# The first stage of an eight-core transformer kernel: packed inputs, a query weight in four loads, and values repeated by matmuls

## The edit

The host lays out x, the context (transposed), and the weights of queries, keys, values and output in the order of the on-chip tiles, with the key weight doubled, and joins the five small constants in one array. x goes first on SyncE's queue, the query weight follows in four loads, each with a semaphore of its own, and the context, the key and value weights, the constants and the repeat matrices go on ScalarE's queue. GpSimd computes the low parts of context and weights, ahead of its layer norm work. TensorE runs 10 matmuls on a tile of ones first, then the keys, the values once, and two matmuls with 0/1 matrices that repeat the values over the partitions; the nine transfers are gone, and GpSimd lays out the values before the pipeline starts. The transposes of x, their copies and the queries of pair 0 go by sequence and not by column half, with 6 further transposes as filler behind each. In the diff, lines of the semaphore tables and of renamed tiles are left out.

```diff
 def prologue(nc, d, st, m):
...
     BK = B * SK
...
-        w_raw = m.sb("w_raw", [P, DC, 2 * DK0])
-        wk, wv = m.split("wk", [P, DC, P]), m.split("wv", [P, DC, DK0])
-        ctx_in = m.sb("ctx_in", [SK, B, D])
-        ctxT_ps = [banks.ps(f"ctxT_ps{c}") for c in range(DC)]
-        key_ps = banks.ps("key_ps")
+        w_raw = m.sb("w_raw", [P, DC, 3 * DK0])
+        wkv0 = m.split("wkv0", [P, DC, 3 * DK0])
+        v_once, v_copied = m.sb("v_once", [P, B, DK0]), m.sem("v_copied")
+        ctx_in = m.sb("ctx_in", [P, DC, BK])
+        warm_ps = [banks.ps(f"spare_ps{i}") for i in range(3)][2]
+        val_ps, key_ps, once_ps = banks.ps("val_ps"), banks.ps("key_ps"), banks.ps("once_ps")
...
         @block.sync
         def _(sp):
-            sp.dma_start(ctx_in[:, :, :], d["ctx"].rearrange("b k e -> k b e")).then_inc(ctx_read, 16)
-            sp.dma_start(st.ident[:, :], d["ident"]).then_inc(ident_in, 16)
             for b in range(B):
-                sp.dma_start(st.x[:, b, :, :], d["x"][b].rearrange("(q p) e -> p q e", p=P)).then_inc(st.x_in[b], 16)
-            load_raw(sp, d, st, ("L0_xattn_W_q", "L0_xattn_W_o"), (st.wq_in, st.wo_in))
-            sp.dma_start(st.head_mask0[:, :], d["head_mask0"]).then_inc(st.const_in, 16)
-            sp.dma_start(st.head_mask1[:, :], d["head_mask1"]).then_inc(st.const_in, 16)
-            sp.dma_start(st.tail_mask[:, :], d["tail_mask"]).then_inc(st.const_in, 16)
+                sp.dma_start(st.x[:, b, :, :], d["x"][:, b, :, :]).then_inc(st.x_in[b], 16)
+            size = DC * H * DK0 // st.wq_pieces
+            for i in range(st.wq_pieces):
+                sp.dma_start(st.raw[:, i * size:(i + 1) * size], d["wq0"][:, i * size:(i + 1) * size]).then_inc(st.wq_in[i], 16)
+            sp.dma_start(st.raw[:, DC * H * DK0:2 * DC * H * DK0], d["wo0"]).then_inc(st.wo_in, 16)
...
             pool.memset(st.minus_half[:, :], -0.5).then_inc(st.half_ready, 1)
             pool.memset(st.half[:, :], 0.5).then_inc(st.half_ready, 1)
-            pool.memset(st.ones[:, :], 1.0).then_inc(st.half_ready, 1)
+            pool.memset(st.keys0[:, :, :, :], 0.0).then_inc(keys_zero, 1)
+            pool.wait_ge(ctxT_hi, 1)
+            nc.gpsimd.tensor_tensor(st.ctxT[1][:, :, :], ctx_in[:, :, :], fp32_of(st.ctxT[0][:, :, :]), ALU.subtract).then_inc(ctxT_lo, 1)
+            pool.wait_ge(w_hi, 1)
+            nc.gpsimd.tensor_tensor(wkv0[1][:, :, :], w_raw[:, :, :], fp32_of(wkv0[0][:, :, :]), ALU.subtract).then_inc(w_lo, 1)
             for f in range(B):
                 ln.inverse_deviation(pool, f)
+            pool.wait_ge(st.const_in, 32)
+            for b in range(B):
+                for part in range(2):
+                    pool.wait_ge((v_hi, v_lo)[part], 2)
+                    nc.gpsimd.tensor_tensor(st.vmain0[b][part][:, :].rearrange("p (h e) -> p h e", h=2),
+                                            fp32_of(v_one[0][part][:, b, :]).unsqueeze(1).to_broadcast([P, 2, DK0]),
+                                            st.head_mask0[:, :].unsqueeze(2).to_broadcast([P, 2, DK0]), ALU.mult).then_inc(st.vals_ready, 1)
+                    nc.gpsimd.tensor_tensor(st.vtail0[b][part][0:TAILS, :, :].rearrange("p j (h e) -> p (j h) e", e=DK0),
+                                            fp32_of(v_one[1][part][0:TAILS, b, :]).unsqueeze(1).to_broadcast([TAILS, 8, DK0]),
+                                            st.tail_mask[0:TAILS, 0:8].unsqueeze(2).to_broadcast([TAILS, 8, DK0]), ALU.mult).then_inc(st.vals_ready, 1)
         @block.tensor
         def _(pe):
-            pe.wait_ge(ident_in, 16)
-            pe.wait_ge(ctx_read, 16)
-            for c in range(DC):
-                for b in range(B):
-                    last = nc.tensor.transpose(ctxT_ps[c][:, b * SK:(b + 1) * SK], ctx_in[0:SK, b, c * P:(c + 1) * P],
-                                               st.ident[0:SK, 0:SK])
-                last.then_inc(ctxT_psum, 1)
-            stay_warm(nc, st, key_ps, 22)
-            pe.wait_ge(ctxT_lo, DC)
-            pe.wait_ge(wk_ready, 1)
+            pe.wait_ge(st.half_ready, 1)
+            for _ in range(10):
+                nc.tensor.matmul(warm_ps[:, 0:P], st.ones[:, :], st.ones[:, :], start=True, stop=True)
+            pe.wait_ge(ctxT_lo, 1)
+            pe.wait_ge(w_lo, 1)
             for n, (c, (a, b)) in enumerate((c, ab) for c in range(DC) for ab in PASSES):
-                last = nc.tensor.matmul(key_ps[:, 0:BK], wk[a][:, c, :], st.ctxT[b][:, c, :], start=n == 0, stop=n == 5)
+                last = nc.tensor.matmul(key_ps[:, 0:BK], wkv0[a][:, c, 0:2 * DK0], st.ctxT[b][:, c, :], start=n == 0, stop=n == 5)
             last.then_inc(key_psum, 1)
+            for b in range(B):
+                for n, (c, (x, y)) in enumerate((c, ab) for c in range(DC) for ab in PASSES):
+                    last = nc.tensor.matmul(once_ps[0:SK, b * DK0:(b + 1) * DK0], st.ctxT[x][:, c, b * SK:(b + 1) * SK],
+                                            wkv0[y][:, c, 2 * DK0:], start=n == 0, stop=n == 5)
+            last.then_inc(once_psum, 1)
+            pe.wait_ge(v_copied, 1)
+            pe.wait_ge(st.const_in, 32)
+            for k, repeat in enumerate((st.repeat_main, st.repeat_tail)):
+                last = nc.tensor.matmul(val_ps[0:rows[k], k * B * DK0:(k + 1) * B * DK0], repeat[0:SK, :], v_once[0:SK, :, :],
+                                        start=True, stop=True)
+            last.then_inc(val_psum, 1)
         @block.scalar
         def _(act):
-            for i, name in enumerate(("L0_xattn_W_k", "L0_xattn_W_v")):
-                act.dma_start(w_raw[:, :, i * DK0:(i + 1) * DK0], d[name].rearrange("(c p) n -> p c n", p=P)).then_inc(w_in, 16)
-            for c in range(DC):
-                act.wait_ge(ctxT_psum, c + 1)
-                nc.scalar.copy(st.ctxT[0][:, c, :], ctxT_ps[c][:, 0:BK]).then_inc(ctxT_hi, 1)
-            act.wait_ge(w_in, 32)
-            for out, lo in ((wk[0][:, :, 0:DK0], 0), (wk[0][:, :, DK0:P], 0), (wv[0][:, :, :], DK0)):
-                nc.scalar.copy(out, w_raw[:, :, lo:lo + DK0]).then_inc(w_hi, 1)
+            act.dma_start(ctx_in[:, :, :], d["ctxT"]).then_inc(ctx_read, 16)
+            act.dma_start(w_raw[:, :, :], d["wkv0"]).then_inc(w_in, 16)
+            act.dma_start(st.consts[:, :], d["consts"]).then_inc(st.const_in, 16)
+            act.dma_start(st.repeats[:, :], d["repeats"]).then_inc(st.const_in, 16)
+            act.wait_ge(ctx_read, 16)
+            nc.scalar.copy(st.ctxT[0][:, :, :], ctx_in[:, :, :]).then_inc(ctxT_hi, 1)
+            act.wait_ge(w_in, 16)
+            nc.scalar.copy(wkv0[0][:, :, :], w_raw[:, :, :]).then_inc(w_hi, 1)
+            act.wait_ge(key_psum, 1)
+            act.wait_ge(keys_zero, 1)
+            for h in range(2):
+                half = slice(h * DK0, (h + 1) * DK0)
+                nc.scalar.copy(st.keys0[half, :, h, :], key_ps[half, 0:BK].rearrange("p (b k) -> p b k", b=B)).then_inc(st.keys_ready, 1)
+            act.wait_ge(once_psum, 1)
+            nc.scalar.copy(v_once[0:SK, :, :], once_ps[0:SK, 0:B * DK0].rearrange("p (b n) -> p b n", b=B)).then_inc(v_copied, 1)
+            act.wait_ge(val_psum, 1)
+            for k in range(2):
+                nc.scalar.copy(v_one[k][0][0:rows[k], :, :],
+                               val_ps[0:rows[k], k * B * DK0:(k + 1) * B * DK0].rearrange("p (b n) -> p b n", b=B)).then_inc(v_hi, 1)
         @block.vector
         def _(dve):
-            ln.statistics(dve, 0, 0, st.x_in[0], 16)
-            for c in range(DC):
-                dve.wait_ge(ctxT_hi, c + 1)
-                nc.vector.tensor_tensor(st.ctxT[1][:, c, :], ctxT_ps[c][:, 0:BK], fp32_of(st.ctxT[0][:, c, :]),
-                                        ALU.subtract).then_inc(ctxT_lo, 1)
-            ln.statistics(dve, 1, 0, st.x_in[1], 16)
-            dve.wait_ge(w_hi, 2)
-            for h in range(2):
-                part = wk[1][:, :, h * DK0:(h + 1) * DK0]
-                last = nc.vector.tensor_tensor(part, w_raw[:, :, 0:DK0], fp32_of(wk[0][:, :, h * DK0:(h + 1) * DK0]), ALU.subtract)
-            last.then_inc(wk_ready, 1)
-            ln.normalise(dve, 0)
-            dve.wait_ge(w_hi, 3)
-            nc.vector.tensor_tensor(wv[1][:, :, :], w_raw[:, :, DK0:], fp32_of(wv[0][:, :, :]), ALU.subtract).then_inc(wv_ready, 1)
-            ln.normalise(dve, 1)
-            dve.wait_ge(key_psum, 1)
-            nc.vector.tensor_copy(st.key0[:, :, :], key_ps[:, 0:BK].rearrange("p (b k) -> p b k", b=B)).then_inc(st.key0_done, 1)
+            for b in range(B):
+                ln.statistics(dve, b, 0, st.x_in[b], 16)
+            for b in range(B):
+                ln.normalise(dve, b)
+            dve.wait_ge(v_hi, 2)
+            for k in range(2):
+                nc.vector.tensor_tensor(v_one[k][1][0:rows[k], :, :],
+                                        val_ps[0:rows[k], k * B * DK0:(k + 1) * B * DK0].rearrange("p (b n) -> p b n", b=B),
```

(161 more changed lines are left out.)

48 lines of the change are left out of this document (6 added, 42 removed).

## The program it belongs to

```python
# x: (16, 256, 256), ctx: (16, 77, 256)
q = (layernorm(x) @ W_q).reshape(B, Sq, 16, 64).transpose(0, 2, 1, 3)   # W_q: (256, 1024)
k = ctx @ W_k                                                           # W_k: (256, 64)
v = ctx @ W_v                                                           # W_v: (256, 64)
scores = jnp.einsum('bhqd,bkd->bhqk', q, k) / 8.0
attn = softmax(jnp.where(tril(Sq, Sk), scores, -1e9))
x = x + jnp.einsum('bhqk,bkd->bhqd', attn, v).transpose(0, 2, 1, 3).reshape(B, Sq, 1024) @ W_o
x = x + ffn0(layernorm(x))
x = x + attention1(layernorm(x), ctx)      # 16 heads of 16 columns, with a relative bias
x = x + mixture(x)                         # 16 experts of 16 slots
```

## Where the time went without the edit

| what | before |
|---|---|
| time, median of 3 runs | 181.73 us (181.23 to 182.51) |
| profiled execution, span of the slowest core | 180.8 us |
| spans of the 8 cores | 176.5 to 180.8 us |
| TensorE matmuls busy | 154.2 us (85%) |
| VectorE busy | 129.8 us (72%) |
| ScalarE busy | 93.7 us (52%) |
| GpSimd busy | 82.7 us (46%) |
| chain of waits, whole span | PE 39%, DVE 25%, ACT 15%, issue 6%, POOL 6%, DMA 6% |
| query weight, 1024 KB in one transfer, issue to landing | 10.0 us |
| small head masks (1 KB and 4 KB), issue to landing | 11.1 and 8.7 us |

### One profiled run, no edit

One profiled execution on the slowest core, in us unless ns is written; L12 is line 12 of the kernel. 1 busy time (PEld: TensorE's weight loads), 2 busy tenths in 40 slices (PEclk: granted clock), 3 DMA queues, 4 the chain that ended last, 5 costly groups with the idle time before them and its releaser, 6 DMA issues.

```text
span 180.8 us, 3214 instructions; the slowest of 8 cores (176.5 to 180.8 us)
## 1 busy us (share of the span) xinstructions
PE 154.2 (85%) x1109; PEld 134.7 (75%) x1109; DVE 129.8 (72%) x268; ACT 93.7 (52%) x269; POOL 82.7 (46%) x140
## 2 busy tenths in 40 slices
PE   0986999998999999995299989877999899888892
PEld 0964767777799999984189878776989689766661
DVE  0376379999874299898986986857799849777143
ACT  2224488899952783544044330228899724357610
POOL 1221088997450000687759942774598623500000
PEclk9998799999999999999969999969999999999999
DMA  4894040000930000511112000974200000000003
GB/s 121 202 297 121 8 126 0 4 2 0 306 161 0 4 0 0 152 44 33 33 30 51 4 0 3 214 179 125 68 0 0 4 0 0 0 7 0 0 4 116
DMA packets 13238, 10.93 MB, mean 60 GB/s; under 512 B 6795, under 2 KB 11989, under 8 KB 13093
## 3 DMA queue, kind: packets, MB, share of 16 engines
q1 hardware_dynamic: 12677, 10.59, 20.8%
q10 hardware_dynamic: 544, 0.13, 0.3%
HBM read 9.42 MB, written 0.52 MB: 55 GB/s over the span
## 4 chain that ended last, share of the span: by engine, by line
PE 39%; DVE 25%; ACT 15%; issue 6%; POOL 6%; DMA 6%; SPq 1%; DVEq 0%; ACTq 0%; POOLq 0%
ACT att_ex L1394 6%; DMA all_raw<-in_L_xattn_W_q 6%; PE att_p_bank L489 4%; PE ffn_o_bank L1713 3%; DVE ffn_hT_lo L1821 3%; DVE ffn_hT_hi L1819 3%; ACT att_ex L556 3%; POOL att_prob L741 2%; PE att_s_bank L435 2%; ACT moe_ex L934 2%; DVE all_xn L257 2%; DVE ffn_w_w_lo L618 2%; PE att_o_bank L473 2%; PE att_o_bank L1343 2%; PE att_o_bank L475 2%
## 5 line engine op out<-in xcount | busy, mean ns | idle before, releaser
L245 POOL TENSOR_SCALAR all_var_eps<-all_mean_var 128x2 f32<-128x2 f32 x8 | 2.1, 267 | 41.4 <-DVE all_mean_var L240 41.2
L741 POOL TENSOR_TENSOR att_prob<-att_ex,att_rinv 128x256 f32<-128x256 f32 x16 | 11.4, 714 | 11.0 <-DVE att_rinv L641 10.9
L556 ACT ACTIVATE att_ex<-att_s_bank,att_mx 128x77 f32<-128x77 f32 x64 | 14.7, 350 | 1.5 <-DVE att_mx L630 1.5
L1757 ACT ACTIVATE ffn_hid<-ffn_h_bank,ffn_b 128x512 f32<-128x512 f32 x8 | 5.5, 688 | 16.4 <-PE ffn_h_bank L1699 10.2
L1556 POOL TENSOR_TENSOR att_prob<-att_ex,att_rinv 128x256 f32<-128x256 f32 x16 | 9.9, 619 | 7.8 <-DVE att_rinv L1468 7.8
L1713 PE MATMUL ffn_o_bank<-ffn_w_w_hi,ffn_hT_hi 128*128 128x256 f32 x32 | 9.4, 294 | 4.4 <-DVE ffn_hT_lo L1821 4.4
L435 PE MATMUL att_s_bank<-att_keys,att_qT 128*128 128x154 f32 x64 | 11.7, 307 | 0.0
L236 DVE BATCH_NORM_STATS2 all_stats<-all_x 128x6 f32<-128x256 f32 x16 | 6.0, 418 | 7.5 <-DMA all_x<-in_x 7.4
L1821 DVE TENSOR_TENSOR ffn_hT_lo<-ffn_hid,ffn_hT_hi 128x512 fp32r<-128x512 f32 x8 | 10.9, 1359 | 0.3
L1713 PEld LDWEIGHTS ffn_o_bank<-ffn_w_w_hi,ffn_hT_hi 128*128 128x128 f32 x32 | 6.3, 197 | 5.2 <-DVE ffn_hT_lo L1821 5.0
L635 DVE TENSOR_REDUCE att_rsum<-att_ex 128x4 f32<-128x308 f32 x16 | 7.6, 474 | 3.4 <-ACT att_ex L556 3.4
(11 more groups left out here) (386 smaller groups left out, 585.6 us busy)
## 6 DMA issues: line engine op xcount, KB each, us to landing
all_raw<-in_L_ffn_w SPq DMA_DIRECT2D x3, 1024.0 KB, 7.9
all_raw<-in_L_xattn_W_q SPq DMA_DIRECT2D x1, 1024.0 KB, 10.0
all_raw<-in_L_xattn_W_o SPq DMA_DIRECT2D x1, 1024.0 KB, 12.2
all_raw<-in_L_ffn_w SPq DMA_DIRECT2D x2, 512.0 KB
all_x<-in_x SPq DMA_DIRECT2D x2, 256.0 KB, 5.8
all_xn<-in_L_xattn_w_kv SPq DMA_DIRECT2D x1, 512.0 KB, 4.6
out<-moe_y SPq DMA_DIRECT2D x4, 128.0 KB, 1.8
all_mu_raw<-in_L_ffn_mu SPq DMA_DIRECT2D x1, 256.0 KB, 6.0
```

What stands on the lines that cost most here:

```text
L556: last = nc.scalar.activation(ex[n % RING][:, r, :], s_bank[n % 2][:, r * SK:(r + 1) * SK], ACT.Exp, bias=mx[n % 2][:, r:r + 1])
L741: nc.gpsimd.tensor_tensor(main, e[:, :, :, 0:MAIN], w.to_broadcast([P, NC, 2, MAIN]), ALU.mult).then_inc(p_ready, 1)
```

## Forecast, written ahead of the run

The prediction took the first stage as bound by the query weight. Savings of 2.9 us (earlier queries), 0.5 us (clock) and 0.6 us (GpSimd) sum to 4.0 us off 181.73 us, giving 177.7 us, range 175.3 to 180.4 us.

## Measured

Slower: a run takes 1.6% more time than it did.

The kernel became slower: 185.51 us (median of 4 executions, 185.12 to 185.70) against 182.12 us for the kernel before on the same chip (181.23 to 183.67). The ratio is 1.0161, with a 95% interval of 1.0084 to 1.0238.

A forecast was written before the change was run, and what follows sets the result against it.

The forecast's parts named there:

- X is first on its queue, so its statistics start near 4.6 us: First stage, loading of x: with x first on its queue, its statistics should start near 4.6 us, against 6.63 us before.
- The query weight is off the path: First stage: the query weight's 1 MB transfer ended the wait at 12.57 us; its first quarter should now land near 8 us.
- The transposes of x start at about 9.7 us, the queries near 12.4 us: First stage, TensorE's order: transposes of x behind keys, values and repeats at about 9.7 us; first queries 2.9 us earlier.
- Half of the 1.1 us of the low clock is saved: First queries, slowed by the clock drop after TensorE's idle stretch: half of the 1.1 us cost is saved, 0.5 us.
- 0.6 us for GpSimd's freed time: Attention loop: GpSimd loses the value layout, 1.00 us of it on the chain; 0.6 us credited, as ScalarE limits next.
- The strongest way to the other side: First stage: repeat matrices land near 12 us and hold x's transposes while the clock falls; queries about 16 us, time 183.0 us.

## Review

### Why the prediction was wrong

The prediction was 177.7 us, 4.0 us under the kernel before. It came out at 185.51 us, 1.6% slower. The main cause of the measured outcome is that the first stage became longer: TensorE reached the first scores later, since x's transposes stand behind the keys, values and repeat matmuls on its in-order queue, and since that queue ran at half clock. The first row maxima came at 21.63 us on the mean of the cores instead of 19.52 us; everything behind took 159.2 us before and 159.55 us after. With the value path moved behind x and twice the filler matmuls in front, and nothing else altered, the mean span of the cores fell from 181.45 to 178.33 us (the kernel before had 178.34 us on the one chip and 178.59 us on the other) and the ratio to the kernel before from 1.0161 to 1.0041 (0.9984 to 1.0098). Each alone gave part: 1.9 us and 1.3 us of the mean span, 1.8 us and 1.6 us of the first row maxima. How the loss divides beyond that is not settled, since one hides the other.

**Forecast: X is first on its queue, so its statistics start near 4.6 us.** This came true on four cores only (4.22 to 4.70 us), one of each pair (0/1, 2/3, 4/5, 6/7); on the other four, the late cores here, they started at 6.30 to 6.87 us, little sooner than before (6.34 to 7.58 us), and the context, issued at the same time, was as late. The prediction took one core's bandwidth as free. From 2 to 5 us one core of a pair moved 289 GB/s and the other 136 GB/s, and then 75 against 313; before, both had about 205 and then 175 and 207. With x issued only behind the context, all eight cores began to round the context at 3.9 us, but had x at 7.2 to 9.3 us. The Trainium skill, "HBM Reference", Specifications (TRN2), says that the two cores of a pair share the bandwidth of their memory; the traces fit that, as what one core gained the other lost, with the addition that over the first microseconds the shares were far from equal. Why the larger loads part the cores and those before do not was not tried.

**Forecast: The query weight is off the path.** Right, though its first quarter, expected near 8 us, landed at 7.8 to 11.2 us: its four loads were issued from 1.64 us on and landed after 8.7 us in the median, its first rounding stood behind the value copies and began at 13.4 us or later, and the chain of waits no longer holds its transfer. It was worth little, because what replaced it was longer.

**Forecast: The transposes of x start at about 9.7 us, the queries near 12.4 us.** This is the step that failed. The queue order was seen, but priced too low: measured were 12.8 to 14.6 us for the transposes and 16.6 to 18.65 us for the queries, on the mean of the cores 13.8 and 17.65 us, that is 4.1 and 5.25 us later than forecast. Four things were short. On the late cores the keys waited for context and weights, rounded by ScalarE and finished by GpSimd at 0.83 and 1.00 us, until 9.3 to 10.2 us. The matmuls behind were given no half clock: on the slowest core keys, values and repeats took 1.53, 1.50 and 1.22 us, and 0.87, 0.81 and 0.71 us with 20 instead of 10 matmuls on ones in front (on core 6 both times). The filler transposes behind each half of x (twice 1.28 us in the chain) were not priced at all; without them the queries started 0.6 us earlier, but all twelve matmuls ran at half clock on every core (2.90 us), and the first row maxima came 1.1 us later. And on the other four cores the transposes waited for the repeat matrices until about 12 us.

**Forecast: Half of the 1.1 us of the low clock is saved.** The reverse happened. The 10 matmuls on ones ended at 5.6 us, TensorE idled to 10.1 us on the slowest core, and the granted clock stood at 0.50 from 10 to 15 us and at 0.55 to 20 us. Before, the 22 filler transposes had bridged that time; on core 1 the clock was low from about 16.6 to 20 us only, and on four of the eight cores not at all in this stage. Taking those 22 away from the kernel before cost 0.75% (0.33 to 1.17) by itself. The 1.1 us itself was too low: the twelve query matmuls took 4.45 us on core 1 before and 3.06 us on core 3 at full clock, 1.4 us less.

**Forecast: 0.6 us for GpSimd's freed time.** Nothing came of it. From the first row maxima to the end of attention 0 the cores took 51.02 us before and 50.99 us after. GpSimd's busy time in the first 39.4 us of it fell from 24.20 to 17.00 us, while TensorE was busy for 37.30 and 37.31 us of them. That fits a stage whose end TensorE's queue sets, and not GpSimd. A place on the chain of waits was taken for a place on the limit.

**"The strongest way to the other side"** named the late repeat matrices that hold the transposes while the clock falls, with queries near 16 us and 183.0 us. Much of that happened on four cores (repeat matmuls from 11.9 to 12.4 us, queries at 16.6 to 17.5 us). But 183.0 us is 0.7% above the kernel before, so even this case lay within 1%; the outcome that came, slower by over 1%, had a chance of 0.05. Three of the other four cores were late through the context, the fourth through context and repeat matrices (13.1 us), and these four reached the first row maxima at 22.3 us on their mean, against 20.95 us. About 0.2 us of the loss lies outside the spans (the time exceeds the longest span by 2.1 us after and by 1.86 us before); what it is was not looked for.

### What to carry to other kernels

Before work is put on an engine in place of a transfer, list what stands behind it on that engine's in-order queue: here 3.4 to 4.9 us passed from the start of x's normalisation to the first transpose of its result, and 0.9 to 1.3 us before. Price the new work at the clock that the idle time ahead of it will leave. And when the time is that of the slowest core, look at the first loads of every core and at the partner that loads beside it, and judge an alteration by all spans as well as by the slowest: with the value path moved, more matmuls in front and the query weight held back, the mean span fell by 3.0 us and the time by 0.5 us.

### What the runs showed of the hardware that was not expected

- Two cores of a pair that start the same loads at once can be served one after the other: in each of the seven profiled executions of the changed kernel and its alterations that load x and context together, exactly one core of each pair began to round its context at 6.5 to 7.3 us and the other at 4.3 to 5.0 us, and which one it was changed from run to run. In the changed kernel the early core of each pair moved 289 to 296 GB/s from 2 to 5 us and the late one 126 to 160 GB/s.
- In the kernel before without its filler transposes, the granted clock of core 6 read 1.00 from 5 to 20 us, while its first query matmuls took 0.45 us each, against 0.25 us on core 7 of the same run.
- Attention 1 took 41.0 to 41.8 us on 43 of the 80 cores profiled here and 42.9 to 43.3 us on the other 37, whichever of the ten kernels it was. The 37 are exactly those whose granted clock fell to 0.50 for a while about 10 us into that layer; why it fell on some cores and not on others is open. So one profiled core says little about a difference of 2 us.
